# A transformer block on one core: the feed-forward's tail split wider, P by single steps, the second expert weights on another queue

### What is the reference?

```python
xn = _layernorm(x)
x = x + _L0_attn_ref(xn, ...) + _L0_ffn_ref(xn, ...)   # 8 experts, each row goes to one
xn = _layernorm(x)
x = x + _L1_attn_ref(xn, ...) + _L1_ffn_ref(xn, ...)

# expert e, for its rows (w1: 1024 x 256, w2: 256 x 1024)
h = relu(_layernorm(xs, ln_g[e], ln_b[e]) @ w1[e].T + b1[e])
ye = xs + h @ w2[e].T + b2[e]

# _L1_ffn_ref, rank 64
P = xn @ U1
H = gelu(P @ V1 + b1)
Q = H @ U2
return Q @ V2 + b2
```

### What was edited?

The tail gets six steps where it had four, with one step left empty between its two products and after the second. The lane of `turn_n` and `near` advances at every step, after one empty step, where it advanced at every second one. The second weights are loaded by GpSimd's queue; ScalarE's queue keeps the first weights, and each kind has its own semaphore. Two semaphores of the normalisation are replaced by two that already exist, with the counts shifted.

```diff
         elif b + 1 < NB:
-            lanes.append((chain(e.turn_n(b + 1), e.near(b + 1)), 2))
+            lanes.append((chain(steps(1), e.turn_n(b + 1), e.near(b + 1)), 1))
...
     def tail(self, b):
-        return steps(4)
+        return steps(6)
...
# TensorE
     def experts_begin(self, p):
         e, s = self.e, self.s
         e.wait_ge(s.tex, 1)
-        e.wait_ge(s.d_wh[p], 16 * 2 * NE)
+        e.wait_ge(s.d_w1, 16 * NE * (p + 1))
+        e.wait_ge(s.d_w2, 16 * NE * (p + 1))
...
# TensorE's and VectorE's tail, after each of the two products and adds
-            yield
+            yield from steps(2)
...
# ScalarE
     def load_w(self, p, x, z):
+        if z:
+            return
...
-            e.wait_ge(s.y_mm if z else s.up_mm, TM)
-        if z == 0:
-            d = self.raw.dma_start(m.W1[:, x, :, :], ...)
-        else:
-            d = self.raw.dma_start(m.W2[:, x, :], m.w2[:, x, 1024 * p:1024 * p + 1024])
-        d.then_inc(s.d_wh[p], 16)
+            e.wait_ge(s.up_mm, TM)
+        self.raw.dma_start(m.W1[:, x, :, :], ...).then_inc(s.d_w1, 16)
...
# GpSimd
+    def load_w(self, p, x, z):
+        if z == 0:
+            return
+        e, m, s = self.e, self.m, self.s
+        if p == 0:
+            e.wait_ge(s.d_h0[x], 16)
+        else:
+            e.wait_ge(s.y_mm, TM)
+        self.nc.gpsimd.dma_start(m.W2[:, x, :], m.w2[:, x, 1024 * p:1024 * p + 1024]).then_inc(s.d_w2, 16)
```

More of the change, by code:

```diff
@@ L474, in __init__ @@
         self.d_x = [sem(f"d_x{b}") for b in range(NB)]
-        self.d_w, self.d_wh = sem("d_w"), [sem("d_wh0"), sem("d_wh1")]
+        self.d_w, self.d_w1, self.d_w2 = sem("d_w"), sem("d_w1"), sem("d_w2")
         self.d_b, self.d_b1 = sem("d_b"), sem("d_b1")
         self.d_l0, self.d_l1, self.d_l2 = sem("d_l0"), sem("d_l1"), sem("d_l2")
-        self.seed = sem("seed")
-        self.rstd = sem("rstd")
         self.seed0, self.rstd0 = [sem("seed00"), sem("seed01")], [sem("rstd00"), sem("rstd01")]
@@ L1374, in begin @@
         self.s1 = 0
-        self.rstds = 0
+        self.rstds = len(GROUPS)
         nc.vector.memset(m.bt, 0.0).then_inc(s.b_zero, 1)
@@ L1437, in seed @@
         nc.vector.tensor_scalar(y.bitcast(I32), w.bitcast(I32), -1.0, 1597463007.0,
-                                ALU.mult, ALU.add).then_inc(s.seed, 1)
+                                ALU.mult, ALU.add).then_inc(s.seed0[0], 1)
         self.rstds += 1
@@ L1451, in norm @@
         n = yield from self.seed(m.mv[:, 4 * b:4 * b + 4, 1], m.rs[:, 4 * b:4 * b + 4], 4 * b, 4 * b + 4, a)
-        e.wait_ge(s.rstd, n)
+        e.wait_ge(s.rstd0[0], n)
         for k in range(4):
@@ L1928, in load_w @@
             e.wait_ge(s.bsplit, 1)
-            if z == 0:
-                e.wait_ge(s.af_mm, x + 1)
-                if x:
-                    e.wait_ge(s.d_xT[x], 16)
-            else:
-                e.wait_ge(s.d_h0[x], 16)
-        else:
-            e.wait_ge(s.y_mm if z else s.up_mm, TM)
-        if z == 0:
-            d = self.raw.dma_start(m.W1[:, x, :, :], m.w1[:, x, :].rearrange("p (c n) -> p c n", c=2)[:, :, 512 * p:512 * p + 512])
-        else:
-            d = self.raw.dma_start(m.W2[:, x, :], m.w2[:, x, 1024 * p:1024 * p + 1024])
-        d.then_inc(s.d_wh[p], 16)
+            e.wait_ge(s.af_mm, x + 1)
+            if x:
+                e.wait_ge(s.d_xT[x], 16)
+        else:
+            e.wait_ge(s.up_mm, TM)
+        self.raw.dma_start(m.W1[:, x, :, :], m.w1[:, x, :].rearrange("p (c n) -> p c n", c=2)[:, :, 512 * p:512 * p + 512]
+                           ).then_inc(s.d_w1, 16)
     def high(self, u, z, bank, bias):
@@ L2065, in tail @@
         self.nc.scalar.copy(m.QS[b % 2], m.qb[b % 2][:, :]).then_inc(s.qs_done, 1)
-        yield from steps(4)
+        yield from steps(6)
     def high1(self, u, z):
@@ L2130, in newton @@
         self.rstds += 1
-        e.wait_ge(s.seed, self.rstds)
+        e.wait_ge(s.seed0[0], self.rstds)
         for i, x in enumerate(self.iterate(y, m.nu[:, lo:hi], m.nt[:, lo:hi], m.nw[:, lo:hi])):
             if i == 2:
-                x.then_inc(s.rstd, 1)
+                x.then_inc(s.rstd0[0], 1)
             yield
```

### What did one profiled run look like?

One profiled execution on the slowest core, in us unless ns is written; L12 is line 12 of the kernel. 1 busy time (PEld: TensorE's weight loads), 2 busy tenths in 40 slices (PEclk: granted clock), 3 DMA queues, 4 the chain that ended last, 5 costly groups with the idle time before them and its releaser, 6 DMA issues.

```text
span 1964.1 us, 31719 instructions
## 1 busy us (share of the span) xinstructions
PE 1795.0 (91%) x10745; PEld 880.7 (45%) x10745; DVE 1254.4 (64%) x3788; ACT 1023.1 (52%) x2064; POOL 338.6 (17%) x525
## 2 busy tenths in 40 slices
PE   4868999999889999997789898999999999999987
PEld 2313555555344555541234344445554454545443
DVE  6675555555644555557553766778786777777673
ACT  1444565655546555655554344555554555555544
POOL 2222211121111222113443101101010101111000
PEclk7878999999989999998999899999999999999999
DMA  6655432343754443332105243655454455555330
GB/s 160 181 142 139 79 65 75 79 90 73 180 111 74 65 71 60 53 48 78 51 22 80 37 63 50 82 77 82 77 72 72 66 78 75 85 75 74 61 50 23
DMA packets 144654, 155.79 MB, mean 79 GB/s; under 512 B 24696, under 2 KB 131472, under 8 KB 144496
## 3 DMA queue, kind: packets, MB, share of 16 engines
q1 hardware_dynamic: 123584, 114.71, 35.5%
q0 software_dynamic: 9024, 14.42, 4.1%
q10 hardware_dynamic: 11888, 24.64, 3.8%
HBM read 55.93 MB, written 33.69 MB: 46 GB/s over the span
## 4 chain that ended last, share of the span: by engine, by line
PE 68%; DVE 11%; DMA 7%; SPq 5%; issue 4%; ACT 3%; POOL 2%; ACTq 0%; DVEq 0%; POOLq 0%
PE p_PV L1138 12%; PE p_S L1121 9%; PE p_S L1065 5%; PE p_S L1082 5%; SPq L2307 5%; PE p_Ma L1341 4%; DMA t_R<-t_msp 4%; PE p_Ma L1221 4%; PE p_S L1198 4%; DVE p_S L1509 3%; PE p_S L1125 2%; PE p_Ma L1364 2%; PE p_Mb L1198 2%; DVE t_mx L1495 1%; PE p_S L1221 1%
## 5 line engine op out<-in xcount | busy, mean ns | idle before, releaser
L1969 ACT ACTIVATE t_R<-p_S 128x512 f32<-128x512 f32 (+1 forms) x1216 | 682.4, 578 | 552.2 <-PE p_S L1125 396.8
L1509 DVE CUSTOM_DVE_ANT_0 p_S<-p_S,t_NM 128x128 f32<-128x128 f32 x1008 | 474.7, 515 | 201.4 <-PE p_S L1082 198.4
L1121 PE MATMUL p_S<-t_R 99*128 99x512 bf16 (+3 forms) x1536 | 475.2, 333 | 34.6 <-DMA t_R<-t_msp 17.3
L1495 DVE TENSOR_REDUCE t_mx<-p_S 128x1 f32<-128x512 f32 x512 | 347.9, 686 | 242.3 <-PE p_S L1065 240.1
L1138 PE MATMUL p_PV<-t_R 128*17 128x512 f32 (+3 forms) x3072 | 329.8, 502 | 1.2 <-issue 1.0
L1082 PE MATMUL p_S<-t_R 96*128 96x128 bf16 x1008 | 255.3, 305 | 19.1 <-DMA t_R<-t_spl 10.4
L1121 PEld LDWEIGHTS p_S<-t_R 99*128 99x128 bf16 x1536 | 150.9, 98 | 173.4 <-ACT t_R L1969 69.0
L1065 PE MATMUL p_S<-t_R 96*128 96x512 bf16 x512 | 202.1, 397 | 26.6 <-DVE t_mx L1495 16.2
L2171 POOL CAST t_spl<-t_rr 128x512 bf16<-128x512 f32 x80 | 49.5, 619 | 911.1 <-DVE t_rr L1467 911.1
L1125 PE MATMUL p_S<-t_NM 128*128 128x128 bf16 x1024 | 199.4, 220 | 0.0
L1509 DVE DVE_READ_ACCUMULATOR2_ANT t_mx<- 128x1 f32 x1024 | 143.9, 140 | 0.1
(11 more groups left out here) (282 smaller groups left out, 2157.2 us busy)
## 6 DMA issues: line engine op xcount, KB each, us to landing
t_R<-t_spl SPq DMA_DIRECT2D x480, 128.0 KB
t_R<-in_w ACTq DMA_DIRECT2D x32, 512.0 KB, 8.1
t_R<-ks SPq DMA_DIRECT2D x96, 128.0 KB
ks<-t_spl SPq DMA_DIRECT2D x16, 384.0 KB, 5.2
hTd<-t_NM SPq DMA_DIRECT2D x39, 128.0 KB
ysd<-t_NM SPq DMA_DIRECT2D x39, 128.0 KB
t_NM<-hTd SPq DMA_DIRECT2D x39, 128.0 KB, 2.5
ysd<-t_NM POOLq DMA_DIRECT2D x39, 128.0 KB, 3.1
```

The source lines that it names most:

```text
L1121: t = self.nc.tensor.matmul(bank[:, z, :], ka[0:99, h, kb * 128:(kb + 1) * 128], qa[0:99, h, n0:512], start=True, stop=not u.causal)
L1495: nc.vector.tensor_reduce(m.mx[:, g, 4 * j + qb:4 * j + qb + 1], m.S1[s1_bank(k)][:, :], AX.X, ALU.max).then_inc(s.s1_read, 1)
L1509: x = nc.vector.tensor_tensor_reduce(out=sc, in0=sc, in1=m.maskq[:, 512 - n:512], scale=1.0, scalar=NEG, op0=ALU.add, op1=ALU.max, accum_o ...
L1969: nc.scalar.activation(m.P1X[kb][j0 // per] if u.causal else m.P[p % 2][:, j0:j0 + per, :], m.s2_bank(k)[:, 0:per * n].rearrange("p (j n) ...
```

### How long did it take before?

| what | before |
|---|---|
| median of 3 runs | 1966.15 us (1963.6 to 1976.36) |
| the profiled execution's own time | 1965.93 us |
| its span in the profile | 1964.1 us |
| TensorE (PE) busy | 1795.0 us, 91% |
| VectorE (DVE) busy | 1254.4 us, 64% |
| ScalarE (ACT) busy | 1023.1 us, 52% |
| GpSimd (POOL) busy | 338.6 us, 17% |
| PE busy and granted clock, 120 to 140 us | 13.45 of 20 us, 0.77 |
| PE busy and granted clock, 140 to 160 us | 14.33 of 20 us, 0.54 |
| PE busy and granted clock, 540 to 560 us (second half's weights) | 13.24 of 20 us, 0.74 |
| PE busy and granted clock, 960 to 980 us (second feed-forward) | 16.65 of 20 us, 1.00 |
| PE busy and granted clock, 980 to 1000 us | 15.71 of 20 us, 1.00 |
| PE busy and granted clock, 1090 to 1100 us (its end) | 7.42 of 10 us, 0.67 |

### Faster or slower?

The kernel needs nearly the same time, 0.42% less.

In 20 executions each the kernel after took 1963.16 us in the median (1958.16 to 1969.11), the kernel before 1971.86 us (1963.6 to 1979.24). The ratio is 0.9958 with a 95% interval of 0.9947 to 0.9970: faster by 0.42%, or 8.3 us of 1971.86 (the two medians themselves differ by 8.7 us). The forecast was 0.57% (1955 of 1966.15). The profiled execution of after took 1963.03 us, its span is 1960.9 us.

What follows compares the result with a forecast made beforehand. TensorE was taken as the bound, with short gaps deciding and VectorE limiting the gain. 8 us for the feed-forward plus 2 and 1.5 for the loads made 11.5 us, about 1955 us, range 1944 to 1965.

Steps and rivals of the forecast that it cites:

- The two waits of a block: Second feed-forward, TensorE idle before the tail's second product and the next block's first hidden product: 2.3 of 3.1 us gained, first three blocks.
- 0.5 to 1 us for each of the next three: Second feed-forward, the three blocks after the first three: little waiting there, so a gain of 0.5 to 1 us each.
- the prediction's 8 us for the feed-forward: Second feed-forward: about 8 us gained in all, from the first three blocks and the next three.
- The loads: Experts' second weights on GpSimd's queue: about 2 us gained in the first half, 1 to 2 us in the second.
- another queue would move the same bytes in nearly the same time: Experts' second half: transfers fill the DMA engines almost throughout, so changing queue gains only 1 to 2 us.
- The way to the other side: GpSimd's load burst delays running attention's transfers; earlier P makes TensorE wait for ScalarE's copies, 2 us in seven blocks: about 1972 us.

### Why was the prediction right in its direction and wrong in its terms?

**The main cause.** The gain is made in the second feed-forward and nowhere else that the trace shows: TensorE's waits there for VectorE's add and for P, which the change aimed at, fall from 11.5 us in all to 1.0 us (and 1.2 us for which the profile shows no cause). From the first to the last product of a tail it takes 127.37 us (966.06 to 1093.43) where it took 135.25 us (965.97 to 1101.22), 7.9 us less, beside 8.3 us measured over the runs. With the feed-forward's part alone on the kernel before the ratio was 0.9961 (0.9943 to 0.9979), with the whole change 0.9958. The wider tail alone gave 0.9967 (0.9949 to 0.9985), which the runs do not tell from the whole change: what single-step P gained on top of it in the first four blocks (65.82 to 58.45 us) it nearly gave back in the other three (60.35 to 66.97 us).

**The two waits of a block: right in kind, undersized, and not separable.** The prediction saw two gaps in each block, one before the tail's second product, one before the next block's first hidden product, and counted 2.3 us gain for each of the first three blocks, by one part of the change for each gap. These three gained 4.15, 2.44 and 2.49 us, 9.1 us where 6.9 were counted; the first had the longest wait, 2.79 us. With the fourth it is 9.7 us (68.19 to 58.45). Both gaps hang on one order of work on VectorE, whose 3.39 us of waiting for GpSimd stayed: with the wider tail alone the wait for P stayed at 1.72 us and the four blocks gained 2.4 us; with P by single steps alone the tail's wait grew from 1.42 to 3.11 us, and they lost 2.5 us, in part by a granted clock of 0.57 and 0.58 behind the longer waits. Together they gained more than the sum of the two.

**The step that failed: "0.5 to 1 us for each of the next three" blocks.** The first of the three gained 0.66 us, as counted. The other two also make the second attention's queries and keys. There P by single steps costs: TensorE makes P right before a projection that must wait until VectorE has emptied its bank, and VectorE has the rest of P in front of that. The wait grew from 1.44 to 2.06 us in both, and the two blocks took 45.25 us where they took 42.23, 3.0 us lost instead of 1 to 2 us gained. Of these 3.0 us, 1.7 go with a lower clock: the second of the two took 23.47 us beside the first's 21.78, with a granted clock of 0.83 from 1050 to 1060 us, right behind the longer wait. The prediction named only the little waiting of these blocks and did not mention the projection. With P put back to every second step in these two blocks alone they took 39.74 us, and the kernel took 1949.98 us against 1968.24 for the kernel before, ratio 0.9908 (0.9891 to 0.9925). The single-step P in these blocks is therefore what the change gave back. That the prediction's 8 us for the feed-forward stand so near the measured 7.9 us is luck: a larger gain in the first blocks and 1.2 us in the last, which it did not count, less a loss that it did not have. Its own terms, 3 times 2.3 us and 3 times 0.5 to 1 us, also add up to 8.4 to 9.9 us and not to 8.

**The loads: 3.5 us counted, about nothing handed on.** The prediction counted 2 us for the first half of the experts' weights and 1 to 2 us for the second. In the trace of after the first half's wait of 3.57 us is gone and the kernel is 3.2 us ahead, more than was counted. The second half added nothing: the lead fell to 2.1 us. The forecast that another queue would move the same bytes in nearly the same time held there: the last load was issued 4.57 us earlier (534.83 against 539.40) and landed 1.45 us earlier (546.52 against 547.97), and the DMA share from 520 to 540 us was 1.05 beside 1.07; the 1 to 2 us counted beside that forecast did not come. The Trainium skill, "Trainium Kernel Development and Optimization", Key Constraints, says that the queues of the several engines run on the same 16 DMA engines and that issuing from several saves only issue time; the trace agrees. What the prediction did not look for is the end of layer 0: there SyncE starts layer 1's first weights by itself, and the gather of the experts' rows, which GpSimd issues behind other work, falls among them. VectorE waited 4.30 us for it before and 6.16 us after, and of a lead of 2.0 us at 919 us there is 0.1 us left at 936 us, and to the end of layer 0. With those weights held until the gather had landed it waited 3.42 us and the feed-forward began 2.6 us earlier. With the loads changed alone the feed-forward began 2.3 us later than before, yet the ratio was 0.9977 (0.9956 to 0.9999), so a gain of a few us by the loads is not settled: the times lean to it, and no trace shows where it would come from.

**The way to the other side** was thought to be GpSimd's burst of loads and TensorE waiting for ScalarE's copies of the transposes. GpSimd did send four loads in 2.1 us; of the lead of 3.2 us, 1.1 us went while the second half's loads ran, and the rest 0.4 ms later. TensorE's waits for ScalarE did not grow: from 960 to 1110 us they are 0.8 us after and 1.3 us before. The waits that P by single steps brought were for VectorE: with it alone the kernel took 1973.29 us against 1968.13, ratio 1.0029 (1.0007 to 1.0051). That this is near the 1972 us named is chance, as the mechanism was another.

**The time itself.** 1955 us was worked out from a median of 1966.15 us in 3 runs; in 20 runs the kernel before stands at 1971.86 us. Of 11.5 us forecast, 8.3 us came.

### What carries over to other kernels?

Where two gaps of one block wait for the same in-order engine, price them together and follow that engine's order: taking one away alone can lengthen the other, as single-step P did here (1.42 to 3.11 us). Then walk through every kind of block that the loop has: a reordering that pays in blocks with one set of lanes can cost in blocks that have a further lane, and can be made to depend on the block (39.7 instead of 45.3 us for two of them). A lead gained early can be lost at a later meeting point with transfers that start by themselves: here 1.9 us of it went between 919 and 936 us, behind one gather.

### What did the runs show of the hardware that was not expected?

VectorE waited longer for a gather of 128 rows the less it was ahead of bulk loads of another queue. The first row is a trial of this, with the loads held back; the others only go along with it. All eight traces, start of GpSimd's gather, start of the first large load of layer 1 on SyncE's queue, and VectorE's wait for the gather:

| kernel | gather, us | load, us | wait, us |
|---|---|---|---|
| whole change, layer 1's first weights held back | 919.67 | 923.95 | 3.42 |
| feed-forward part alone | 922.30 | 923.27 | 4.30 |
| before | 922.02 | 922.88 | 4.30 |
| P by single steps alone | 921.09 | 921.95 | 4.49 |
| whole change, P by second steps in the two blocks with projections | 922.96 | 922.97 | 5.51 |
| after | 920.06 | 920.10 | 6.16 |
| wider tail alone | 919.21 | 919.35 | 6.29 |
| loads alone | 919.26 | 918.58 | 7.75 |

The Trainium skill, "DMA: Bandwidth & Descriptors", section "Queues, rings and completion order", has each DMA engine take turns between the queues that have work, packet by packet. A wait that grew to 7.75 us beside the bulk loads is in keeping with that; the turns themselves are not seen in these traces.

The rest of layer 1, from the same GpSimd instruction behind the feed-forward to the end, has the same work in all eight kernels and took between 820.1 us (loads alone) and 827.9 us (after). So one span tells little of a change of 0.4%, while the length of a stretch at full clock repeats: the two blocks of 42.23 us in before took 42.22 us with the loads alone, and 39.75 and 39.74 us in the two kernels that share the wider tail and P by second steps there.

The granted clock fell at the feed-forward's end in some of the kernels: it was 0.50 from 1094 to 1106 us in before and from 1088 to 1096 us in after, and 1.00 with the wider tail alone (1074 to 1094 us) and with P by second steps in two blocks (1070 to 1090 us). The last two tail products took 2.04 and 2.07 us in before and after, at the lower level of 1.2 GHz, and 1.10 and 1.13 us with the wider tail alone, at the full 2.4 GHz. So part of what these two kernels gain comes by the clock. Which gap decides it was not tried.
